# Two copies of the exponent's row tables in a gated cross-attention block on one core

**Profile.** How to read it: one execution, slowest core, us unless ns; L and a number is a source line. 1 busy time by engine, 2 the same in 40 slices (tenths; PEclk the granted TensorE clock), 3 DMA queues, 4 the chain that set the end, 5 groups by cost and what they waited for, 6 DMA issues and landing times.

```text
span 444.9 us, 8629 instructions
## 1 busy us (share of the span) xinstructions
PE 378.3 (85%) x3325; PEld 300.4 (68%) x3340; DVE 255.2 (57%) x597; ACT 125.7 (28%) x261; POOL 135.7 (31%) x210
## 2 busy tenths in 40 slices
PE   1427987775989899999999999999999989869776
PEld 1415665563868767876887788778768877567554
DVE  5448334547344855766674768467756746712655
ACT  1147232722231223224223304222232222212020
POOL 8508531247104810360073017203700630301000
PEclk9987756755575689998988999899989978956989
DMA  4922711390347043734850572338137403922000
GB/s 130 297 72 53 201 24 34 98 72 0 71 106 69 2 74 100 46 74 71 107 68 26 117 78 51 51 109 61 51 50 124 45 6 83 97 35 27 25 24 24
DMA packets 142488, 31.69 MB, mean 71 GB/s; under 512 B 124640, under 2 KB 140256, under 8 KB 142448
## 3 DMA queue, kind: packets, MB, share of 16 engines
q1 hardware_dynamic: 141952, 31.01, 40.5%
q10 hardware_dynamic: 496, 0.13, 0.1%
HBM read 20.18 MB, written 10.62 MB: 69 GB/s over the span
## 4 chain that ended last, share of the span: by engine, by line
PE 65%; DVE 10%; DMA 6%; POOL 6%; issue 5%; ACT 4%; SPq 3%; POOLq 0%; DVEq 0%; ACTq 0%
PE w L1161 7%; PE bank_x L1161 6%; PE bank_x L1162 6%; PE bank_x L1163 6%; PE bank_o L1324 5%; PE w L1163 5%; PE w L1162 5%; PE bank_m L1310 4%; PE w L1175 4%; DMA q_grp<-q_dram 3%; PE w L1349 3%; SPq L529 2%; PE w L1168 2%; PE w L1272 2%; PE w L1271 2%
## 5 line engine op out<-in xcount | busy, mean ns | idle before, releaser
L1141 DVE SCALAR_TENSOR_TENSOR work<-bank_x,gate,work 128x256 f32<-128x256 f32 x128 | 61.6, 482 | 31.0 <-PE bank_x L1163 27.3
L722 POOL TENSOR_TENSOR gpw<-gmv 128x2 f32<-128x2 f32 x8 | 2.0, 245 | 189.6 <-DVE gmv L903 189.6
L1161 PE MATMUL bank_x<-we_hi,h_hi 128*128 128x512 f32 x128 | 58.6, 458 | 1.3 <-issue 1.1
L1162 PE MATMUL bank_x<-we_lo,h_hi 128*128 128x512 f32 x128 | 53.5, 418 | 0.0
L1163 PE MATMUL bank_x<-we_hi,h_lo 128*128 128x512 f32 x128 | 53.2, 416 | 0.0
L1324 PEld LDWEIGHTS bank_o<-vals,cell 128*128 128x128 f32 x256 | 35.7, 218 | 3.0 <-DVE cell L1067 1.0
L1161 PEld LDWEIGHTS bank_x<-we_hi,h_hi 128*128 128x128 f32 x128 | 26.8, 209 | 14.0 <-issue 7.1
L1324 PE MATMUL bank_o<-vals,cell 128*128 128x33 f32 x256 | 35.0, 296 | 0.8 <-DVE cell L1067 0.8
L1161 PE MATMUL w<-q_grp,kv_all 128*128 128x16 f16 x256 | 26.3, 178 | 5.4 <-DMA q_grp<-q_dram 5.4
L1163 PEld LDWEIGHTS bank_x<-we_hi,h_lo 128*128 128x128 f32 x128 | 26.0, 203 | 6.2
L1161 PEld LDWEIGHTS w<-prob_hi,kv_all 128*128 128x128 f16 x256 | 25.7, 118 | 6.2 <-issue 6.2
(11 more groups left out here) (255 smaller groups left out, 948.4 us busy)
## 6 DMA issues: line engine op xcount, KB each, us to landing
kv_dram<-kv_nat SPq DMA_DIRECT2D x8, 512.0 KB, 2.8
kv_all<-kv_dram SPq DMA_DIRECT2D x64, 64.0 KB, 4.2
vals<-in_ctx SPq DMA_DIRECT2D x16, 128.0 KB, 3.4
we_raw<-in_L_ffn_We SPq DMA_DIRECT2D x2, 1024.0 KB, 7.9
work<-in_x SPq DMA_DIRECT2D x8, 256.0 KB, 2.7
q_dram<-q_nat SPq DMA_DIRECT2D x8, 256.0 KB, 2.1
q_grp<-q_dram SPq DMA_DIRECT2D x8, 256.0 KB, 6.1
o_dram<-work SPq DMA_DIRECT2D x8, 256.0 KB
```

The costliest lines, as they stand in the source:

```text
L1141: dve.scalar_tensor_tensor(out=acc[:, j, :], in0=bank_x[k % 2][:, u * D:(u + 1) * D], scalar=gate[:, j, ex:ex + 1], in1=(base if ex == 0 e ...
L1161: pe.matmul(dst, a_hi, b_hi, start=start, stop=False, skip_group_check=True)
L1162: pe.matmul(dst, a_hi, b_lo, start=False, stop=False, skip_group_check=True)
```

**Starting point.**

| what | value |
|---|---|
| median of 3 runs | 446.83 us (442.11 to 454.26) |
| profiled execution, time and span | 446.62 us, 444.9 us |
| granted TensorE clock, mean | 0.835 |
| PE busy | 378.3 us, 85% |
| DVE busy | 255.2 us, 57% |
| POOL busy | 135.7 us, 31% |
| ACT busy | 125.7 us, 28% |
| chain that ended last | PE 65%, DVE 10%, DMA 6%, POOL 6%, issue 5%, ACT 4%, SPq 3% |

**Reference program.**

```python
log_f = log_sigmoid(fg)
cs = cumsum(log_f, axis=1)
log_D = where(tril, cs[:, :, None] - cs[:, None, :], -inf) + ig[:, None, :]
max_log_D = max(log_D, axis=-1, keepdims=True)
D_mat = exp(log_D - max_log_D)
C = einsum('hsd,htd->hst', qh, kh) / sqrt(DH) * D_mat
normalizer = maximum(abs(C.sum(-1, keepdims=True)), exp(-max_log_D))
h = einsum('hst,htd->hsd', C / (normalizer + EPS), vh)
# then layernorm, x + tanh(g) * h, head attention, mixture of experts
```

**Change tried.** The tables m_rows and a_rows get 64 partitions in place of 32, and what stood at partitions 0 to 26 stands at 32 to 58 as well. GpSimd makes the constant rows with six selections over 64 partitions, SyncE fetches the batch's rows with eight transfers, and the products for bank_m read the first copy and those for bank_s the second, in alternation. The wait for both banks to be free now stands ahead of the first product.

```diff
@@ -188,8 +188,8 @@
 
         m_part = sb("m_part", [P, 3, S], BF16)
         a_part = sb("a_part", [P, 3, S], BF16)
-        m_rows = sb("m_rows", [32, NH, S], BF16)
-        a_rows = sb("a_rows", [32, S], BF16)
+        m_rows = sb("m_rows", [64, NH, S], BF16)
+        a_rows = sb("a_rows", [64, S], BF16)
         wg_b = sb("wg_b", [P, NJ, NH])
         kw = sb("kw", [P, NH, DH])
         state = sb("state", [P, NC, HH, VW])
@@ -410,8 +410,10 @@
                 sp.wait_ge(a_split, 1 if b < 2 else 2)
                 wait(sp, mb_ready, HH * b)
                 for k in range(3):
-                    sp.dma_start(m_rows[SLOPE + k:SLOPE + k + 1, :, :], m_part[rows_of(b), k, :]).then_inc(mload, 16)
-                sp.dma_start(a_rows[0:SLOPE, :], a_part[rows_of(b), :, :]).then_inc(mload, 16)
+                    for r in (SLOPE + k, 32 + SLOPE + k):
+                        sp.dma_start(m_rows[r:r + 1, :, :], m_part[rows_of(b), k, :]).then_inc(mload, 16)
+                for r in (0, 32):
+                    sp.dma_start(a_rows[r:r + SLOPE, :], a_part[rows_of(b), :, :]).then_inc(mload, 16)
 
             def load_vals(b):
 
@@ -567,10 +569,11 @@
                 for buf, v in ((mask4, 0.0), (block_mask, 1.0)):
                     made(pool.memset(buf[:, :, :], v))
                 for k in range(3):
-                    pool.wait_ge(const_chain, n)
-                    made(pool.affine_select(out=m_rows[0:SLOPE, :, :], in_=m_rows[0:SLOPE, :, :],
-                                            compare_op=ALU.not_equal, fill=-1.0, base=-k,
-                                            pattern=[[-3, NH], [0, S]], channel_multiplier=1))
+                    for r in (0, 32):
+                        pool.wait_ge(const_chain, n)
+                        made(pool.affine_select(out=m_rows[:, :, :], in_=m_rows[:, :, :],
+                                                compare_op=ALU.not_equal, fill=-1.0, base=-k - r,
+                                                pattern=[[-3, NH], [0, S]], channel_multiplier=1))
                 for m, fill in ((neg_ident, -1.0), (ident_bf, 1.0)):
                     made(pool.affine_select(out=m[:, :], in_=m[:, :], compare_op=ALU.not_equal, fill=fill,
                                             base=0, pattern=[[-1, P]], channel_multiplier=1))
@@ -1284,16 +1287,16 @@
 
                     p = int(piece[-1])
                     if p == 0:
-                        pe.wait_ge(mload, 64 * (b + 1))
+                        pe.wait_ge(mload, 128 * (b + 1))
                     if b == 0:
                         pe.wait_ge(consts, 2)
                     for i in range(2):
-                        hh = 2 * p + i
                         fill(bank_pair[i], c_ready, HH * b + 2 * p + 2)
-                        for j in range(NJ):
-                            pe.matmul(bank_pair[i][:, j * NC * P:(j + 1) * NC * P],
-                                      a_rows[0:SLOPE + 3, j * P:(j + 1) * P],
-                                      m_rows_v[0:SLOPE + 3, :, hh, j * P:(j + 1) * P], start=(j == 0), stop=False,
+                    for j in range(NJ):
+                        for i in range(2):
+                            r = slice(32 * i, 32 * i + SLOPE + 3)
+                            pe.matmul(bank_pair[i][:, j * NC * P:(j + 1) * NC * P], a_rows[r, j * P:(j + 1) * P],
+                                      m_rows_v[r, :, 2 * p + i, j * P:(j + 1) * P], start=(j == 0), stop=False,
                                       skip_group_check=True)
                     for i in range(2):
                         pe.matmul(bank_pair[i][:, :], ident_bf[:, :], mask4[:, :, :].rearrange("p k s -> p (k s)"),
```

**After the run.** Run time went up by 2.3%.

The changed kernel takes 460.04 us (median of 4 runs, 453.5 to 466.58) against 446.54 us. The ratio is 1.0227, with a 95% interval of 1.0167 to 1.0288, which is 7.5 to 12.9 us more. The ratio compares only runs within 1.5% of the fastest of the same kernel, which leaves out two of the changed kernel's four, and the medians take all runs, so the ratio is the number to go by. The profiled execution took 453.5 us, its span is 451.8 us, 6.9 us more than before.

The account below looks back on a forecast made before the run. The prediction took GpSimd's constants to bound the head and TensorE, busy 85% of the span, the stages. 6.1 + 2.5 - 3.6 = 5 us on 446.83 gave about 451.5 us, between 447 and 456.5.

Parts of the forecast that it names:

- The main cause: GpSimd's setup ahead of the first normalisation: three more selections add 6.09 us, all on the path of the head.
- the selections cost the same on 64 partitions as on 24: GpSimd's setup: each selection covers 2048 elements in every partition and keeps its price, so three more add 6.09 us.
- nothing else held VectorE there: First normalisation on VectorE: it waits only for GpSimd's rstd, 5.16 us idle before, so all added time counts.
- The second term: First batch's row loads: eight SyncE issues put 2.9 us ahead of the first exponent product, counted as 2.5 us.
- the transfers of the later batches cost nothing: Row loads after the first batch: rows are fetched a stage ahead, so nothing is counted.
- the third term: Exponent's products on TensorE: pairing saves about 0.21 us in each of 16 stages, 3.6 us with some at low clock.
- TensorE is busy 85% of the span, so most of it counts: Exponent's products: why most of the pairing's saving, 16 x 0.21 = 3.4 us, should shorten the whole time.

**Why the prediction was too low.**

The prediction added three terms to 446.83 us: 6.1 us for the constants, 2.5 us for the first batch's transfers, and -3.6 us for products that run in pairs. It came to 451.5 us (the terms add up to 451.8), with a range up to 456.5 us. The kernel took 460.04 us, and by the ratio it lost 7.5 to 12.9 us, 10.1 in the middle, where 5 were forecast.

**The main cause was named.** The loss comes from GpSimd's three added selections, which stand ahead of the rstd (one over the standard deviation) that the first normalisations wait for. Added alone to the kernel before they made it 457.06 us, 3.2% more by the ratio; with the second copy's constant rows made by a transfer in their place, the otherwise changed kernel took 447.09 us, and its loss by the ratio fell from 2.3% to 1.1%. In the changed kernel's trace the selections take 12.36 us in place of 6.09 us, and the first normalisation starts 6.29 us later. That the selections cost the same on 64 partitions as on 24 was read rightly, and so was that nothing else held VectorE there.

**The second term held.** The first product of the exponent waits 2.24 us for the last of the first batch's eight transfers, in place of 0.3 us, and it starts 8.60 us late: 8.6 us by the prediction. That the transfers of the later batches cost nothing held as well: no later product of the exponent waited for them.

**The step that failed** is the third term, and in it "TensorE is busy 85% of the span, so most of it counts". The exponent is built by two pieces in each batch, arg0 and arg1. Their products pair up, and each piece is shorter by 0.21 to 0.22 us, as sized. But the piece behind arg0 multiplies by a maximum that VectorE makes, and it was already waiting. TensorE's timeline shows that wait, in the kernel before and then in the changed one (the bracket is TensorE's idle time ahead of the product, and what ended it):

```profile
316.24 1.16 PE L1349 MATMUL w<-neg_ident,smax_x 128*128 128x128 f32 x8 [0.21 <-DVE smax_x L1075]
```

```profile
326.04 1.16 PE L1352 MATMUL w<-neg_ident,smax_x 128*128 128x128 f32 x8 [0.43 <-DVE smax_x L1078]
```

What arg0 saved is found again as idle time: 0.21 us became 0.43, and from arg0's first product to this one it takes 1.36 us in both. So in such a stage at most arg1's part is left. SyncE's queue gives the length of a whole stage, from one batch's store of q to the next, in the kernel before (three starts) and in the changed one (two):

```profile
251.21 0.36 SPq L521 DMA_DIRECT2D q_dram<-q_nat  x1
...
291.96 0.36 SPq L521 DMA_DIRECT2D q_dram<-q_nat  x1
...
332.79 0.36 SPq L521 DMA_DIRECT2D q_dram<-q_nat  x1
```

```profile
301.97 0.36 SPq L523 DMA_DIRECT2D q_dram<-q_nat  x1
...
342.63 0.36 SPq L523 DMA_DIRECT2D q_dram<-q_nat  x1
```

A stage took 40.75 and 40.83 us before and 40.66 us after, all three at a mean granted clock of 0.96: 0.13 us less where 0.42 was counted. Over eight stages that is an estimate of about 1 us in place of 3.6. The other traces bear it out. Among the stages at 0.96, those with paired products took 40.66 or 40.68 us and those with unpaired ones 40.72 to 40.90 us; with eight transfers a batch and unpaired products they took 40.78 to 40.86 us, so the added transfers cost nothing that is seen there. In the later stages whose arg0 met the low clock, TensorE did not wait behind it, and its saving could count; yet such stages at a mean clock of 0.92 took 41.20 and 41.35 us in the changed kernel and 41.37 us in the kernel before. The timed runs agree that little is left: with 14 of the 16 pieces paired and the first batch fetched and multiplied without the second copy the ratio was 1.006 (1.000 to 1.012), not under 1. With the products unpaired in the changed kernel it was 1.025 (1.012 to 1.038) against 1.0227, which is too wide to tell. With this term mended the sum is 6.3 + 2.3 - 1 = 7.6 us, against 6.9 us in the traced execution and 7.5 to 12.9 us in the timed runs: 454 us, at the lower edge of what was measured.

**What the sum had no term for** is TensorE's clock. With the six selections alone the traced span grew by 13.6 us, beside a head that was 6.1 us late and a low clock that cost 7.3 us more (an estimate: TensorE's busy time in windows of 1 us, times one minus the granted clock, summed over the trace). How much of the work meets which level differs from kernel to kernel, and from run to run. The windows over the same pieces of the head (the second gates and the products behind them), before and then after, give the busy time of each engine, and behind it TensorE's granted clock:

```profile
51.00:60.00 9.00, 9.00 (x45) 6.88 (x42) 2.58 (x6) 0.86 (x3) 0.00 (x0) 0.50 0.12 33
```

```profile
59.00:64.00 5.00, 5.00 (x45) 4.08 (x44) 2.58 (x6) 1.18 (x4) 0.07 (x1) 1.00 0.22 58
```

The same work met 1.2 GHz before and 2.4 GHz in the changed kernel's trace, which gave back some 4 us of the head's delay in that execution; from 80 to 120 us the clock was then 0.50 in place of 0.60 and 0.50. Over the whole traces the cost of the low clock is equal, 61.3 and 61.1 us, so in this pair it explains nothing of the growth.

**What stays open.** The changed kernel's ratio is 10.1 us in the middle, 2.5 us above the mended sum, and no experiment shows where these come from. By their ratios the timed runs with the six selections alone lost 14 us (9.6 to 18.9), and with nine of them 19 us (15.6 to 22.9), where the head lost 6.1 and 13.1; with the six moved behind the first pair's rstd in GpSimd's list, ahead of the second pair's, they lost 7.0 where the head lost 7.3. With the constants by transfer the ratio still is 4.9 us, where the head lost 1.6. In the traced execution with the six selections alone, what the span grew beyond the head, 7.5 us, is about the 7.3 us that the low clock cost. Whether a later head always brings more of it, or whether that was the lot of these runs, was not settled.

**What to carry to other kernels.**

A constant made ahead of the first batch is on the path when the engine that makes it also makes something small that the first batch waits for; here one transfer that an idle queue issued made the same rows and left the first normalisation at its old 16.53 us. Before a shorter product is counted, look at what the same engine waits for next: where it already waits for another engine, the saving only lengthens that wait, however busy the engine is on average. Where the clock has two levels, a few microseconds in the head can be doubled or halved at the end of a single execution (6.1 us became 13.6 with the six selections alone, and 9.0 became 4.3 with the pairing undone), and a range should hold that.

**What the runs showed of the hardware that I had not expected.**

Products on different groups of partitions do not only pair with the partner that the program gives them. In arg1, the second of the two pieces that build a batch's exponent, the program has the product for bank_m (partitions 0 to 26) first, and the trace has both of those for bank_s (partitions 32 to 58) first, at 217.06 us, 0.01 us after a bias product on partitions 0 to 2 with which bank_m's, at 217.28 us, would have had to share its rows. The order is the same in arg1 of every batch but the first. The Trainium skill says in "TensorE: Matmul & The Clock Gate", section "Step-by-step: what each phase is for", that weight loads are pulled ahead and the products themselves stay in program order; by the starts in this trace the products of a free group went ahead of earlier ones, and the measurement decides.

GpSimd's time for a selection was the same for 24 and for 64 partitions: 6.09 us for three over 24 partitions, 12.36 us for six over 64, and 18.61 us for nine, 2.03 to 2.07 us for each.
